# Attention: splitting the normed rows in token layout and turning them by DMA

## What was changed

`xn` is no longer turned by TensorE. ScalarE writes its HI half, VectorE its LO half, in token layout, to a bf16 buffer `xgb` of 112 token rows (100 used, the rest zero), and the sync engine turns this by one DMA (`turn_row`) into `xgT`, where each batch now has 112 columns (`SPAD`), of which the matmuls read 100. The projections and the new values wait for that DMA (`xg_in`). In the loop, `turn_row(b + 2)` stands in the sync engine's order behind `turn_keys(b + 2)` and `load_ctx(b + 4)`. ScalarE's and VectorE's passes over the row come earlier within the iteration than before. To make room in SBUF, `near0` and `step0`, used once near the end, lie in a context buffer.

```diff
-        xgT = [sb(f"xgT{k}", [P, 2, DC, NB * S], BF16) for k in range(2)]
+        xgT = [sb(f"xgT{k}", [P, 2, DC, NB * SPAD], BF16) for k in range(2)]
+        xgb = [sb(f"xgb{k}", [SPAD, 2, D], BF16) for k in range(2)]
...
-        row0, step0 = sb("row0", [P, D]), sb("step0", [P, D])
-        near0, xb0 = sb("near0", [P, D]), sb("xb0", [P, 2, D], BF16)
+        row0, step0 = sb("row0", [P, D]), crow[(B - 1) % 2][:, 1, :]
+        xb0 = sb("xb0", [P, 2, D], BF16)
+        near0 = crow[(B - 1) % 2][:, 0, :]
...
+                def turn_row(n):
+                    u, i = n // NB % 2, n % NB
+                    sp.wait_ge(xg_hi, n + 1)
+                    apart(sp)
+                    sp.wait_ge(xg_lo, n + 1)
+                    apart(sp)
+                    if n >= 2 * NB:
+                        sp.wait_ge(vn_ps, n // NB * NB - NB)
+                        apart(sp)
+                    sp.dma_start_transpose(
+                        xgT[u][:, :, :, i * SPAD:(i + 1) * SPAD].rearrange("p h c s -> p (h c) s"),
+                        xgb[n % 2][:, :, :].rearrange("p h d -> p (h d)")).then_inc(xg_in[n % 2], 16)
...
                 turn_keys(0)
                 load_ctx(2)
+                for n in range(NB):
+                    turn_row(n)
...
                         turn_keys(b + 2)
                     if b + 4 < B:
                         load_ctx(b + 4)
+                    if b + NB < B:
+                        turn_row(b + NB)
                     if b >= 1:
                         send(b - 1)
...
                 def rows_hi(n):
-                    u, i = n // NB % 2, n % NB
-                    act.wait_ge(x_ps, n + 1)
-                    act.activation(xgT[u][:, HI, :, i * S:(i + 1) * S],
-                                   bank[6][:, 0:DC * S].rearrange("p (c s) -> p c s", c=DC),
-                                   ACT.Copy).then_inc(xg_hi, 1)
+                    act.wait_ge(xn_done, n + 1)
+                    if n >= 2:
+                        act.wait_ge(xg_in[n % 2], 16 * (n // 2))
+                    act.activation(xgb[n % 2][0:S, HI, :], xn[:, :], ACT.Copy).then_inc(xg_hi, 1)
...
                         norm(b + NB)
+                        rows_hi(b + NB)
                     act.wait_ge(nmax_done, b + 1)
...
-                    if b + NB < B:
-                        rows_hi(b + NB)
                     tile_hi(b)
...
                 def rows_lo(n):
-                    u, i = n // NB % 2, n % NB
                     dve.wait_ge(xg_hi, n + 1)
-                    dve.tensor_tensor(xgT[u][:, LO, :, i * S:(i + 1) * S],
-                                      bank[6][:, 0:DC * S].rearrange("p (c s) -> p c s", c=DC),
-                                      xgT[u][:, HI, :, i * S:(i + 1) * S], ALU.subtract).then_inc(xg_lo, 1)
+                    dve.tensor_tensor(xgb[n % 2][0:S, LO, :], xn[:, :], xgb[n % 2][0:S, HI, :],
+                                      ALU.subtract).then_inc(xg_lo, 1)
...
                     new_values_lo(b)
+                    if b + NB < B:
+                        rows_lo(b + NB)
                     inverse(b)
...
-                    if b + NB < B:
-                        rows_lo(b + NB)
                     tile_lo(b)
...
-                def turn_rows(n):
-                    pe.wait_ge(xn_done, n + 1)
-                    if n >= 1:
-                        pe.wait_ge(xg_lo, n)
-                    for c in range(DC):
-                        ins = pe.transpose(bank[6][:, c * S:(c + 1) * S], xn[:, c * P:(c + 1) * P],
-                                           ident[0:S, 0:S])
-                    ins.then_inc(x_ps, 1)
-
                 def project(t):
                     u = t % 2
-                    pe.wait_ge(xg_hi, t * NB + NB)
-                    pe.wait_ge(xg_lo, t * NB + NB)
+                    for k in range(2):
+                        pe.wait_ge(xg_in[k], 16 * t + 16)
...
-                                ins = pe.matmul(bank[4 + q % 4][:, 0:NB * S],
-                                                wT[:, h, c, w, (q % DC) * P:(q % DC + 1) * P], xgT[u][:, a, c, :],
+                                ins = pe.matmul(bank[4 + q % 4][:, 0:NB * S].rearrange("p (i s) -> p i s", s=S),
+                                                wT[:, h, c, w, (q % DC) * P:(q % DC + 1) * P],
+                                                xgT[u][:, a, c, :].rearrange("p (i s) -> p i s", s=SPAD)[:, :, 0:S],
                                                 start=n == 0, stop=n == 11)
...
-                    pe.wait_ge(xg_hi, b + 1)
-                    pe.wait_ge(xg_lo, b + 1)
+                    pe.wait_ge(xg_in[b % 2], 16 * (b // 2) + 16)
...
                     turn_prob(b)
-                    if b + NB < B:
-                        turn_rows(b + NB)
                     turn_tile(b)
```

More of the change, by code:

```diff
@@ L1352, in attention_phase @@
     KPAD = 368
+    SPAD = 112
     KR = [(0, 128), (128, 128), (256, KPAD - 256)]
@@ L1396, in attention_phase @@
         scale_done = sem("ascale_done")
-        x_ps, xg_hi, xg_lo = sem("x_ps"), sem("xg_hi"), sem("xg_lo")
+        xg_hi, xg_lo, xg_in = sem("xg_hi"), sem("xg_lo"), [sem(f"xg_in{k}") for k in range(2)]
         qk_ps, qk_hi, qk_lo = sem("qk_ps"), sem("qk_hi"), sem("qk_lo")
@@ L1517, in _ @@
                 pool.memset(power0[:, :], -0.5).then_inc(const_set, 1)
-                pool.wait_ge(const_set, 7)
+                for k in range(2):
+                    pool.memset(xgb[k][:, :, :], 0.0).then_inc(const_set, 1)
+                pool.wait_ge(const_set, 9)
                 def norm(n):
@@ L1585, in _ @@
                         pool.wait_ge(round0, 1)
-                        pool.tensor_tensor(blocks(near0[:, :]), blocks(near0[:, :]), wide(scale0[:, :], MXB),
+                        pool.tensor_tensor(blocks(near0), blocks(near0), wide(scale0[:, :], MXB),
                                            ALU.mult).then_inc(dq0, 1)
                         pool.wait_ge(hi0, 1)
-                        pool.tensor_tensor(xb0[:, LO, :], near0[:, :], xb0[:, HI, :], ALU.subtract).then_inc(lo0, 1)
+                        pool.tensor_tensor(xb0[:, LO, :], near0, xb0[:, HI, :], ALU.subtract).then_inc(lo0, 1)
             @block.scalar
@@ L1634, in norm @@
                     if n >= 1:
-                        act.wait_ge(x_ps, n)
+                        act.wait_ge(xg_lo, n)
                     act.activation(xn[:, :], row_of(n), ACT.Identity, scale=rstd[:, k:k + 1],
                                    bias=shift[:, k:k + 1]).then_inc(xn_done, 1)
-                act.wait_ge(const_set, 7)
+                act.wait_ge(const_set, 9)
                 values_hi(0)
@@ L1673, in _ @@
                 act.wait_ge(dq0, 1)
-                act.activation(xb0[:, HI, :], near0[:, :], ACT.Copy).then_inc(hi0, 1)
+                act.activation(xb0[:, HI, :], near0, ACT.Copy).then_inc(hi0, 1)
                 attended_hi(B - 1)
@@ L1780, in add @@
                                              in1=row, op0=ALU.mult, op1=ALU.add).then_inc(x3_done, 1)
-                dve.wait_ge(const_set, 7)
+                dve.wait_ge(const_set, 9)
                 tile_blocks(0)
@@ L1847, in _ @@
                     if b == B - 2:
-                        mx_round(dve, st, row0[:, :], inv0[:, :], near0[:, :], step0[:, :])
-                        dve.tensor_tensor(near0[:, :], near0[:, :], step0[:, :], ALU.subtract).then_inc(round0, 1)
+                        dve.wait_ge(v_lo, 3 * B)
+                        mx_round(dve, st, row0[:, :], inv0[:, :], near0, step0)
+                        dve.tensor_tensor(near0, near0, step0, ALU.subtract).then_inc(round0, 1)
                 attended_lo(B - 1)
@@ L1893, in new_values @@
                         for a, h in PAIRS:
-                            ins = pe.matmul(bank[2][0:S, :], xgT[u][:, a, c, i * S:(i + 1) * S], wT[:, h, c, WV, :],
+                            ins = pe.matmul(bank[2][0:S, :], xgT[u][:, a, c, i * SPAD:i * SPAD + S], wT[:, h, c, WV, :],
                                             start=n == 0, stop=n == 11)
@@ L1962, in turn_tile @@
                     ins.then_inc(w_ps, 1)
-                for n in range(NB):
-                    turn_rows(n)
                 project(0)
```

## The computation

```python
# x is (32, 100, 512), k_cache = v_cache = ctx_2048 (32, 361, 512)
def _L1_xattn_ref(x, mask, k_cache, v_cache, wq, wk, wv, wo):   # x is _layernorm(x)
    q = jnp.einsum('bsd,ed->bse', x, wq)
    k_new = jnp.einsum('bsd,ed->bse', x, wk)
    v_new = jnp.einsum('bsd,ed->bse', x, wv)
    k = jnp.concatenate([k_cache, k_new], axis=1)
    v = jnp.concatenate([v_cache, v_new], axis=1)
    scores = jnp.einsum('bqd,bkd->bqk', q, k) * scale
    attn = jax.nn.softmax(scores, axis=-1)
    out = jnp.einsum('bqk,bkd->bqd', attn, v)
    return jnp.einsum('bqd,ed->bqe', out, wo)
```

## Baseline

| | before |
|---|---|
| median of 3 runs | 2136.82 us |
| profiled execution, its own time | 2136.3 us |
| its span in the trace | 2134.6 us |
| PE busy | 1906.9 us (89%) |
| DVE busy | 1462.8 us (69%) |
| POOL busy | 839.2 us (39%) |
| ACT busy | 606.5 us (28%) |
| 1000 to 1300 us, inside the attention phase: PE busy | 298.94 of 300 us |
| the same stretch: DVE, POOL, ACT busy | 242.52, 193.68, 133.61 us |
| the same stretch: mean busy share of the 16 DMA engines | 0.75 |

### Profiler output for the unedited kernel

One profiled execution on the slowest core, in us unless ns is written; L12 is line 12 of the kernel. 1 busy time (PEld: TensorE's weight loads), 2 busy tenths in 40 slices (PEclk: granted clock), 3 DMA queues, 4 the chain that ended last, 5 costly groups with the idle time before them and its releaser, 6 DMA issues. The chain is left out here.

```text
span 2134.6 us, 36464 instructions
## 1 busy us (share of the span) xinstructions
PE 1906.9 (89%) x12995; PEld 1160.7 (54%) x13071; DVE 1462.8 (69%) x2579; ACT 606.5 (28%) x1181; POOL 839.2 (39%) x699
## 2 busy tenths in 40 slices
PE   3628889989699983999999999899999999999997
PEld 1215455456477762878887887344444444444443
DVE  2186667662488773887788777577777777777774
ACT  0131231221366652444444443111111111111110
POOL 3034424431132325666666663233333333333332
PEclk8758999999899996999999999999999999999999
DMA  9682412301688855877787772433332333233232
GB/s 316 210 284 74 149 52 90 113 26 50 228 267 276 273 180 143 190 167 168 171 180 166 162 172 50 132 65 73 69 69 64 72 70 68 59 70 67 64 64 49
DMA packets 360952, 278.31 MB, mean 130 GB/s; under 512 B 249414, under 2 KB 278086, under 8 KB 360592
## 3 DMA queue, kind: packets, MB, share of 16 engines
q1 hardware_dynamic: 350704, 255.40, 45.0%
q0 software_dynamic: 10144, 21.53, 3.8%
HBM read 164.32 MB, written 60.34 MB: 105 GB/s over the span
## 5 line engine op out<-in xcount | busy, mean ns | idle before, releaser
L2232 PE MATMUL bank<-gateT,xqT 128*128 128x512 bf16 x1150 | 266.6, 381 | 11.1 <-PEq L172 5.0
L2232 PE MATMUL bank<-upT,xqT 128*128 128x512 bf16 x1200 | 275.3, 379 | 0.0
L2246 PE MATMUL bank<-downT,mhT 128*128 128x512 bf16 x1200 | 269.2, 381 | 6.6 <-DMA mhT<-hb 6.6
L2120 POOL TENSOR_TENSOR hq<-hr,hscale 128x1024 f32<-128x1024 f32 x50 | 95.6, 1911 | 292.9 <-DVE hr L2196 292.9
L2232 PEld LDWEIGHTS bank<-gateT,xqT 128*128 128x128 bf16 x1200 | 117.5, 98 | 152.1 <-issue 9.9
L2246 PEld LDWEIGHTS bank<-downT,mhT 128*128 128x128 bf16 x1200 | 117.8, 98 | 150.2 <-DMA mhT<-hb 7.1
L2232 PEld LDWEIGHTS bank<-upT,xqT 128*128 128x128 bf16 x1200 | 117.4, 98 | 141.6
L2186 DVE TENSOR_TENSOR hraw<-mact,bank 128x512 f32<-128x512 f32 x100 | 68.4, 684 | 126.4 <-ACT mact L2151 126.4
L2151 ACT ACTIVATE mact<-bank 128x512 f32<-128x512 f32 x100 | 59.3, 593 | 318.0 <-PE bank L2232 318.0
L1310 PE MATMUL bank<-xsT,gu 128*128 128x256 bf16 (+1 forms) x1152 | 129.8, 274 | 14.8 <-DVE gu L1225 14.0
L1879 PE MATMUL bank<-xgT,wT 128*128 128x200 bf16 x1536 | 136.3, 251 | 1.3 <-DVE xgT L1702 1.3
(11 more groups left out here) (264 smaller groups left out, 3603.2 us busy)
## 6 DMA issues: line engine op xcount, KB each, us to landing
crow<-in_ctx SPq DMA_DIRECT2D x32, 512.0 KB, 5.5
arow<-in_ctx SPq DMA_DIRECT2D x32, 512.0 KB, 6.1
gu_raw<-in_L_ffn_w_gate SPq DMA_DIRECT2D x16, 704.0 KB, 5.1
gu_raw<-in_L_ffn_w_up SPq DMA_DIRECT2D x16, 704.0 KB, 6.6
slots_d<-zeros SPq DMA_DIRECT2D x4, 2048.0 KB, 15.9
xs<-slots_d SPq DMA_DIRECT2D x16, 512.0 KB
down_raw<-in_L_ffn_w_down SPq DMA_DIRECT2D x16, 512.0 KB
eout_d<-eo SPq DMA_DIRECT2D x32, 256.0 KB, 2.1
```

The source lines that it names most:

```text
L2120: pool.tensor_tensor(blocks(hq[j][:, :]), blocks(hr[:, :]), wide(hscale[:, :], MXB), ALU.mult).then_inc(hdq_done, 1)
L2232: ins = pe.matmul(bank[2 * u + v][:, :], xqT[k][:, a, c, :], w[:, h, c, i0:i0 + D], start=n == 0, stop=n == 11)
L2246: ins = pe.matmul(bank[6 + k][:, :].rearrange("p (r q) -> p r q", r=4), hT[j][:, a, c, :], downT[:, h, 2 * j + c // 4:16:4, c % 4, :], sta ...
```

## On the chip

The kernel now needs 8.5% more time.

The changed kernel took 2318.81 us (median of 3 runs, 2315.23 to 2321.86) where the kernel before took 2136.82 us: a ratio of 1.0849, 95% interval 1.0835 to 1.0864. That is 182 us more. The prediction was 2274 us with a range of 2205 to 2325.

The account below looks back on a forecast made before the run. The prediction took TensorE to set the pace in the attention phase, with new waits for the row's turn: 2136.8 + 142 (15 x 9.5, wait and clock) + 5 (start) - 11 (transposes) = 2274 us, range 2205 to 2325.

Parts of the forecast that it names:

- The wait ahead of the projections: In each odd iteration TensorE waits for the row's turn before the next pair's projections: 8.5 us, between 5.5 and 10.6.
- The forecast's upper bound: Transfers worked off in order: the turn lands 1.3 us after the context's last part, making TensorE wait 10.6 us before projections.
- The clock: After each pause ahead of the projections TensorE's clock is low, adding 1 us to each of 15 waits.
- That taking the rows' 128 transposes off TensorE saves 11.2 us: In the attention phase TensorE sets the pace; removing four transposes, 0.35 us a row, for 32 rows saves 11.2 us.
- the claim that the VectorE passes have slack: ScalarE and VectorE passes over the rows are moved, not removed, and there is slack for them; no cost added.
- The start: The first projection, after a quiet start, loses about 5 us more.
- That the wait isn't absorbed: Moments, splits and key turns before the projections follow TensorE's progress in the same pair, so all 15 waits count.
- the rival forecast: Key splits and turns run ahead once TensorE pauses, the row's turn lands in time: about 2126 us; chance of faster 0.05.

## Afterwards

### Why the prediction was right in direction and short in size

**The main cause.** The turn of the row that TensorE needs at once is issued late in an in-order queue, behind three key turns and 722 KB of context loads. TensorE waits 9.3 us in each of 15 pairs, and the projections after each wait run in part at the lower clock (2.2 us for each). With this turn issued ahead of them in odd iterations alone, and nothing else altered, the kernel took 2164.06 us in place of 2318.81: 155 of the 182 us. In one pair of the changed kernel the turn was issued 5.05 us after the row was ready and landed 7.2 us later; issued first, it went out 0.12 us after the row was ready and landed 3.0 us later.

Of the 45 us between the forecast of 2274 us and the measured time, TensorE's account puts 12 down to longer waits for the turn, 17 to the clock, 10 to waits for VectorE ahead of the output matmuls and 4 to a wait of an early iteration's new values. (The forecast's own terms add up to 2273 us, not 2274.)

**The wait ahead of the projections** was forecast as 8.5 us, between bounds of 5.5 (the turn lands as fast as a key turn) and 10.6 (it lands behind all the context's data). The direction and mechanism were right; the traces show 9.3 us. Both halves of it showed, the late issue and a landing that took 7.4 us by the median. The forecast's upper bound took it that the queue's transfers are worked off strictly in order. With the context loads cut to an eighth of their columns the turn landed in 4.6 us, and the kernel took 2276.47 us, so the bytes ahead do delay it. With the turn put ahead of the context loads but behind the key turns it still took 5.5 us (2277.56 us for the kernel), against 3.0 us where it went first. So something else weighs on it as well: the key turns ahead of it, the loads behind it, or GpSimd's gathers. These are issued in the same stretch (at 1132.09 and 1133.56 in the changed kernel), and no run varied them. The Trainium skill, "DMA: Bandwidth & Descriptors", section "Two DMAs through the same engine are not ordered", says that within one queue of one DMA engine descriptors start in order but are pipelined. The landings of the row's turn, from 2.9 us at the phase's start to 8.6 us in the changed kernel, don't contradict that, and no run here shows the descriptors themselves.

**The clock** was the term mis-sized most: 1 us for each wait, against 2.2 us measured (168.6 - 136.3 us of projections over 15). The row that it was taken from, a pause of 4.96 us in the kernel before, shows a loss of 1.7 us already (4.22 us for 11 matmuls against 2.5). In one pair of the changed kernel the granted clock has a mean of 0.67 in the pause and is 0.50 for the 3 us after it. The loss didn't grow with the pause: with the row's turn issued first in every iteration, pauses of 3.4 to 7.2 us were followed by projections of 9.97 to 11.16 us, and the changed kernel's pauses of 9.3 to 11.0 us by much the same (9.85 to 11.21). With pauses of 1.29 us (the odd iterations' turn issued first) and of 1.5 and 1.6 us (every turn first) they took 8.40 us, so this loss goes with the wait.

**That taking the rows' 128 transposes off TensorE saves 11.2 us** was the step that failed, and with it the claim that the VectorE passes have slack. A busy share of 298.94 of 300 us looked like one engine that sets the pace. In the kernel before, cut to one transpose of four for each row, TensorE did less and the kernel took 2138.46 us, ratio 0.9998. Of the 8.4 us, 6.9 turned into waits for VectorE, ahead of the output projection and of the projections, and a pair took 30.5 us as before. The two engines' chains were equally long. In the changed kernel the one through VectorE is longer: its pass over the row reads SBUF twice and took 1.20 us by the median, where the pass it replaces took 0.56 from PSUM. In odd iterations a pass over the weight tile, which wasn't changed, took 1.06 us too where it had taken 0.42, GpSimd being at work beside it. With the turn's wait gone (the odd iterations' turn issued first), TensorE waited 1.29 us for VectorE in most pairs, and a pair took 31.87 us. With the pass over the row cut to 64 columns as well, 9 to 12 us more came back. This is part of the 25 us that were left (2164.06 against 2138.56 for the kernel before in the same comparison): the attention phase is 22.6 us longer from its first projections to its last matmul group (517.1 us against 494.4), most of it in the 1.35 us more for each pair, and starts 3.3 us later. What the longer pass over the weight tile costs by itself was not tried.

**The start** was forecast as 5 us and is 5.8 us (836.38 to 842.22), with another wait of 4.0 us for the new values of an early iteration.

**That the wait isn't absorbed** held. The key splits and turns follow TensorE: in an odd iteration the issue of the key turns starts 0.43 us before TensorE's new values in the changed kernel and 0.77 us before them in the kernel before, in spite of 9 us of idle TensorE in each pair. This is also why the rival forecast, in which the key turns run ahead during TensorE's pauses and the kernel gets faster (2126 us), didn't come about.

### What to carry to other kernels

Before a transfer replaces work of an engine, look up where it will be issued and what is issued ahead of it; a consumer's deadline, not the place in the program that reads best, decides its place in an in-order queue, and one iteration's parity can matter. Moving more transfers ahead can push loads onto the next deadline, so look at the whole period. A TensorE that is busy 99.6% of the time isn't proof that less work on it saves time: cut a part of that work and time it, since another engine's chain may be just as long.

### What the runs showed of the hardware that was not expected

The issue of a DMA turn doesn't always take the same time. With the row's turn first in every iteration, the three key turns behind it took 7.87 us to issue with all their inputs ready, and a single issue lasted up to 5.37 us; in the kernel before the median is 1.27 us and the longest 3.43. Four turns in a row aren't enough for that: with the turn first in odd iterations alone, the three behind it took 4.10 us. What made the difference is open. Turns and gathers moved few bytes for the time they took. With the turn first in every iteration, in one-microsecond stretches in which the turns and GpSimd's gathers were worked off, the engines moved 86 to 207 GB/s, and 287 to 360 GB/s in the stretches after the loads had been issued.

VectorE's pass over the row, with both inputs in SBUF, was stretched while GpSimd worked. In the changed kernel it overlaps GpSimd's pass over the keys, as the timeline shows:

```profile
1127.88 4.01 POOL L1558 TENSOR_TENSOR V<-arow,V 128x512 bf16<-128x512 f32 x3
...
1128.38 1.20 DVE L1721 TENSOR_TENSOR xgb<-axn,xgb 100x512 bf16<-100x512 f32 x1
```

Its least time is 0.66 us (at 836.12, with none of GpSimd's long passes beside it), its median 1.20 and its longest 1.64. Cut to an eighth of the columns it took between 0.19 and 1.18 us, so the stretching of about 0.5 or 1 us hardly depends on its size. The Trainium skill, "SBUF — State Buffer", section "Who interferes with whom", says that a VectorE instruction with two SBUF inputs contends with a GpSimd instruction that reads SBUF, and that whoever comes second is blocked; these numbers agree: GpSimd's pass had started 0.50 us earlier. The pass that it replaced had one input in PSUM and took 0.54 to 0.57 us throughout.
